# Another spread of the projection chunks over a head pair's steps, the output tensor as accumulator, and the output bias as a product

### Which function is being tuned?

```python
def _L0_xattn_ref(latents, context, ln_l_w, ln_l_b, ln_c_w, ln_c_b, Wq, Wkv, Wo, bo):
    ...
    lat = layernorm(latents, ln_l_w, ln_l_b)
    ctx = layernorm(context, ln_c_w, ln_c_b)
    q = (lat @ Wq).reshape(b, n, H, D).transpose(0, 2, 1, 3)
    kv = ctx @ Wkv
    k, v = jnp.split(kv, 2, axis=-1)
    ...
    attn = jnp.einsum('bhnd,bhsd->bhns', q, k) * scale
    attn = jnp.clip(attn, -11.0, 11.0)
    attn = jax.nn.softmax(attn, axis=-1)
    out = jnp.einsum('bhns,bhsd->bhnd', attn, v)
    out = out.transpose(0, 2, 1, 3).reshape(b, n, INNER)
    return out @ Wo + bo

def _L0_ffn_ref(x, Wg, alpha, ln_w, ln_b, fc1_w, fc1_b, fc2_w, fc2_b):
    ...
    top_vals, top_idx = jax.lax.top_k(logits, TOP_K)
    ...
    for e in range(Wg.shape[1]):
        hdn = _layernorm(xf, ln_w[e], ln_b[e])
        a = jax.nn.gelu(hdn @ fc1_w[e] + fc1_b[e], approximate=True)
        y = a @ fc2_w[e] + fc2_b[e]
        out = out + y * comb[:, e:e + 1]
    return out.reshape(b, s, h)

x = x + _L0_xattn_ref(_layernorm(x, axis=-1), ctx_1024, ...)
x = x + _L0_ffn_ref(_layernorm(x, axis=-1), ...)
```

### What does the change do?

The chunks of the next pair move to steps 2, 4, 5 and 7, and the fifth (second half of the values) moves to step 0 of its own pair. The output tensor, now with the 128 rows for padding, is the accumulator, and the copy at the end goes. The residual on GpSimd goes: x is loaded straight into the place of the residual sum, and the output bias is added by two products at the start of each first part of the output projection.

```diff
-    ctx_in, x_in, lat = tokens[:, 0:ST], tokens[:, ST:ST + NT], tokens[:, ST + NT:ST + 2 * NT]
+    ctx_in, lat = tokens[:, 0:ST], tokens[:, ST:ST + NT]
+
+    def x_of(b):
+        return x1[:, b * NT:(b + 1) * NT, :]
...
-    CHUNK_AT = {0: 0, 2: 1, 5: 2, 6: 3, 7: 4}
+    CHUNK_AT = {2: 0, 4: 1, 5: 2, 7: 3}
+    OWN_CHUNK = CHUNKS - 1
...
-            sp.wait_ge(residual_done, b + 1)
-            sp.wait_ge(lat_normed, b + 1)
             if b < LAST:
-                sp.dma_start(x_in, x_v[b + 1]).then_inc(x_loaded, 16)
+                sp.dma_start(x_of(b + 1), x_v[b + 1]).then_inc(x_loaded, 16)
...
-        def residual(b):
-            pool.wait_ge(x_loaded, b * 16 + 16)
-            pool.wait_ge(bo_in, 16)
-            if b == 0:
-                pool.wait_ge(w_lo_done, 3)
-            pool.tensor_tensor(x1[:, b * NT:(b + 1) * NT, :], x_in,
-                               bo_all[:].unsqueeze(1).broadcast_to([P, NT, D]), ALU.add).then_inc(residual_done, 1)
...
+            if j == 0 and pair > 0:
+                proj_hi_part(pair, OWN_CHUNK)
...
+        act.wait_ge(bo_in, 16)
+        act.activation(bo_parts[:], bo_all[:], ACT.Copy, scale=W_SCALE).then_inc(bo_hi_done, 1)
...
+            if j == 0 and pair > 0:
+                proj_lo_part(pair, OWN_CHUNK)
...
+                    if u == 4:
+                        dve.wait_ge(bo_hi_done, 1)
+                        lo_of(bo_low, bo_all[:], bo_parts[:], W_SCALE).then_inc(bo_lo_done, 1)
+                        dve.wait_ge(bo_lo_done, 1)
+                        dve.tensor_copy(bo_parts[P // 2:, :], bo_low[P // 2:, :]).then_inc(bo_done, 1)
...
+            if part == 0:
+                pe.wait_ge(bo_done, 1)
+                for i in range(2):
+                    pe.matmul(out[:, i * D:(i + 1) * D], bo_share[:], bo_parts[:], start=i == 0, stop=False,
+                              skip_group_check=True)
...
+            if j == 0 and pair > 0:
+                project(pair, OWN_CHUNK)
...
         sp.wait_ge(row_added, TILES * 16)
-        sp.dma_start(out.rearrange("b n d -> (b n) d").rearrange("(p r) d -> p (r d)", p=P),
-                     acc[0:TT * P, :].rearrange("(p r) d -> p (r d)", p=P)).then_inc(stored, 16)
-        sp.wait_ge(stored, 16)
...
-        T["acc"] = nc.dram_tensor("acc", ((TT + 1) * P, D), F32, kind="Internal").ap()
+        T["acc"] = out
...
-    out = nc.dram_tensor("out", (B, N, D), F32, kind="ExternalOutput").ap()
+    out = nc.dram_tensor("out", ((TT + 1) * P, D), F32, kind="ExternalOutput").ap()
```

More of the change, by code:

```diff
@@ L178, in attention_part @@
     o_rec = sb("o_rec", [P, 2, NT], F32)
+    bo_parts, bo_share = sb("bo_parts", [P, D], F16), sb("bo_share", [P, P], F16)
+    bo_low = T["xf"][:, 0, 0:P].bitcast(F16)
     attn = stage[:, 2048:2048 + 2 * NT * P].rearrange("p (r n i) -> p r n i", r=2, n=NT)
@@ L207, in attention_part @@
     rows_cleared = [sem(f"rows_cleared{b}") for b in range(B)]
-    bo_in, wg_in = sem("bo_in"), sem("wg_in")
+    bo_in, wg_in, bo_hi_done, bo_lo_done, bo_done = sem("bo_in"), sem("wg_in"), sem("bo_hi_done"), sem("bo_lo_done"), sem("bo_done")
     ident_done, pool_chain = sem("ident_done"), sem("pool_chain")
@@ L212, in attention_part @@
     ctx_stats_done, ctx_moments, ctx_root_done = sem("ctx_stats_done"), sem("ctx_moments"), sem("ctx_root_done")
-    residual_done, lat_normed, ctx_normed = sem("residual_done"), sem("lat_normed"), sem("ctx_normed")
+    lat_normed, ctx_normed = sem("lat_normed"), sem("ctx_normed")
     turned, affine_done, hi_copied, split_done = sem("turned"), sem("affine_done"), sem("hi_copied"), sem("split_done")
@@ L245, in ended_in @@
         items, pair = [], b * KI + m
+        if j == 0 and pair > 0:
+            items.append(("proj", pair, OWN_CHUNK))
         if pair + 1 < PAIRS and j in CHUNK_AT:
@@ L301, in on_sync @@
         acc_v = T["acc"][0:TT * P, :].rearrange("(b t p) d -> b p t d", b=B, p=P)
-        sp.dma_start(x_in, x_v[0]).then_inc(x_loaded, 16)
+        sp.dma_start(x_of(0), x_v[0]).then_inc(x_loaded, 16)
         sp.dma_start(ctx_in, ctx_v[0]).then_inc(ctx_loaded, 16)
@@ L413, in on_gpsimd @@
         context_root(0)
-        residual(0)
         for b in range(B):
             if b < LAST:
-                residual(b + 1)
                 latents_root(b + 1)
@@ L436, in latent_norm @@
                 act.wait_ge(x_root_done, b + 1)
-            ins = act.activation(lat[:, t, :], x_in[:, t, :], ACT.Identity, bias=x_shift[:, t:t + 1],
+            ins = act.activation(lat[:, t, :], x_of(b)[:, t], ACT.Identity, bias=x_shift[:, t:t + 1],
                                  scale=x_twice[:, t:t + 1])
@@ L566, in on_vector @@
         dve.memset(blank[:], 0.0).then_inc(consts, 1)
+        dve.memset(bo_share[:], 2 / P)
         def lo_of(out, full, hi, scale):
@@ L573, in x_stat @@
                 dve.wait_ge(x_loaded, b * 16 + 16)
-            dve.bn_stats(x_stats[:, t, :], x_in[:, t, :]).then_inc(x_stats_done, 1)
+            dve.bn_stats(x_stats[:, t, :], x_of(b)[:, t]).then_inc(x_stats_done, 1)
         def x_moment(b):
@@ L652, in output @@
             dve.wait_ge(y_ready, out_no(b, part, q) + 1)
-            dve.wait_ge(residual_done, b + 1)
+            dve.wait_ge(lat_normed, b + 1)
             if part > 0:
@@ L1018, in project_out @@
                         ins = pe.matmul(out[:, i * D:(i + 1) * D], attn_t[:, (0, 1, 0)[term], j, n * P:(n + 1) * P],
-                                        (wo_hi, wo_hi, wo_lo)[term][:, j], start=i == 0 and j == js[0] and term == 0,
+                                        (wo_hi, wo_hi, wo_lo)[term][:, j],
+                                        start=part > 0 and i == 0 and j == js[0] and term == 0,
                                         stop=j == js[-1] and term == 2, skip_group_check=True)
@@ L1109, in attention_part, with experts_part @@
     return (on_sync, on_gpsimd, on_scalar, on_vector, on_tensor), shared
-def experts_part(nc, A, T, W, sem, sb, shared, out):
+def experts_part(nc, A, T, W, sem, sb, shared):
     rows, acc, ident, vec_t, ps = T["rows"], T["acc"], T["ident"], T["vec_t"], T["ps"]
@@ L1153, in experts_part @@
         sem("h_ready"), sem("gelu_done"), sem("hid_hi_done"), sem("hid_done"), sem("hid_used"))
-    y_half_done, y_sum_done, y_done, row_added, stored = (
-        sem("y_half_done"), sem("y_sum_done"), sem("y_done"), sem("row_added"), sem("stored"))
+    y_half_done, y_sum_done, y_done, row_added = sem("y_half_done"), sem("y_sum_done"), sem("y_done"), sem("row_added")
     LATE = {0: [(5, 0), (5, 1)], 1: [(5, 2), (5, 3)], 2: [(6, 0), (6, 1)], 3: [(6, 2), (6, 3)], 4: [(7, 0), (7, 1)], 5: [(7, 2), (7, 3)]}
@@ L1205, in on_gpsimd @@
                                     y_out[:, t % Y_RING], None, compute_op=ALU.add).then_inc(row_added, 16)
-            pool.wait_ge(row_added, (t + 1) * 16)
+            if t + 1 < TILES:
+                pool.wait_ge(row_added, (t + 1) * 16)
     def on_scalar(act):
@@ L1448, in program @@
         T["rows"] = nc.dram_tensor("rows_by_expert", (E * REGION + SPARE * P, ROW_W), F32, kind="Internal").ap()
-        T["acc"] = nc.dram_tensor("acc", ((TT + 1) * P, D), F32, kind="Internal").ap()
+        T["acc"] = out
         W = Weights(A, T, sem)
         attention, shared = attention_part(nc, A, T, W, sem, sb)
-        experts, constants_on_gpsimd = experts_part(nc, A, T, W, sem, sb, shared, out)
+        experts, constants_on_gpsimd = experts_part(nc, A, T, W, sem, sb, shared)
         block = ctx.enter_context(nc.Block())
@@ L1499 @@
         aps[name] = nc.dram_tensor(f"in_{name}", a.shape, mybir.dt.from_np(a.dtype), kind="ExternalInput").ap()
-    out = nc.dram_tensor("out", (B, N, D), F32, kind="ExternalOutput").ap()
+    out = nc.dram_tensor("out", ((TT + 1) * P, D), F32, kind="ExternalOutput").ap()
     program(nc, aps, out)
     r = run_bass_kernel_spmd(nc, [arrays], core_ids=[0])
-    return r.results[0]["out"]
+    return r.results[0]["out"][0:TT * P].reshape(B, N, D)
```

### What does the profiler show before the change?

The page is one execution under the profiler, slowest core; times in us unless marked ns, Lnnn a source line. Parts: engine busy times, 40 slices in busy tenths (PEclk is TensorE's granted clock), DMA queues, the critical chain, the costliest instruction groups (busy, mean ns, idle before and its releaser), DMA issues.

```text
span 1044.1 us, 32599 instructions
## 1 busy us (share of the span) xinstructions
PE 925.1 (89%) x13102; PEld 655.7 (63%) x13102; DVE 903.2 (87%) x1620; ACT 804.3 (77%) x1276; POOL 174.2 (17%) x167
## 2 busy tenths in 40 slices
PE   3888999999899999989999999999426999999993
PEld 2456567676567766656776666666324777777772
DVE  6999999899999999999999999999776966666662
ACT  5688888988888897888989889888446866666661
POOL 3220000012200006120000420000341223223231
PEclk9999999999999999999999999999657999999997
DMA  7610000270000045000005500003665422323223
GB/s 269 160 35 2 2 3 2 74 193 22 3 2 2 2 134 138 22 2 2 2 2 159 134 22 2 2 2 103 212 223 163 85 46 48 49 48 47 46 38 101
DMA packets 52416, 67.99 MB, mean 65 GB/s; under 512 B 3424, under 2 KB 48240, under 8 KB 52112
## 3 DMA queue, kind: packets, MB, share of 16 engines
q1 hardware_dynamic: 44608, 56.12, 18.6%
q0 software_dynamic: 7232, 9.60, 5.8%
q10 hardware_dynamic: 432, 0.19, 0.1%
HBM read 35.90 MB, written 32.10 MB: 65 GB/s over the span
## 4 chain that ended last, share of the span: by engine, by line
DVE 46%; PE 36%; ACT 8%; issue 5%; POOL 2%; DMA 2%; SPq 0%; ACTq 0%; DVEq 0%; POOLq 0%
DVE space L634 18%; DVE space L629 9%; DVE w L569 7%; PE ps L1373 6%; PE ps L960 4%; ACT space L480 4%; PE ps L1364 4%; PE ps L1366 3%; PE ps L1365 3%; PE ps L1375 3%; PE ps L918 3%; PE ps L1018 2%; POOL rows_by_expert L409 2%; DVE space L642 2%; PE ps L924 2%
## 5 line engine op out<-in xcount | busy, mean ns | idle before, releaser
L480 ACT ACTIVATE space<-space 128x1024 f16<-128x1024 f32 x256 | 267.7, 1055 | 74.8 <-DVE space L629 74.1
L634 DVE SCALAR_TENSOR_TENSOR space<-space 128x1024 f16<-128x1024 f16 x256 | 313.4, 1226 | 12.7 <-ACT space L480 11.9
L473 ACT ACTIVATE space<-ps 128x1024 f32<-128x1024 f32 x256 | 247.3, 1022 | 14.9 <-PE ps L960 14.7
L977 PE MATMUL ps<-w,space 128*128 128x65 f16 x2048 | 201.1, 195 | 8.6 <-DVE space L634 8.4
L979 PE MATMUL ps<-w,space 128*128 128x64 f16 x2048 | 201.1, 193 | 0.0
L981 PE MATMUL ps<-spare,space 128*128 128x65 f16 x2048 | 200.7, 194 | 0.0
L977 PEld LDWEIGHTS ps<-w,space 128*128 128x128 f16 x2048 | 187.4, 98 | 16.0 <-DVE space L634 10.7
L979 PEld LDWEIGHTS ps<-w,space 128*128 128x128 f16 x2048 | 186.9, 99 | 4.4
L960 PE MATMUL ps<-w 64*128 64x512 f16 x1536 | 188.5, 378 | 0.5 <-ACT space L473 0.5
L981 PEld LDWEIGHTS ps<-spare,space 128*128 128x128 f16 x2048 | 187.0, 97 | 0.0
L629 DVE TENSOR_SCALAR space<-space 128x1024 f32<-128x1024 f32 x256 | 169.8, 701 | 4.3 <-ACT space L473 3.6
(11 more groups left out here) (175 smaller groups left out, 1470.0 us busy)
## 6 DMA issues: line engine op xcount, KB each, us to landing
rows_by_expert<-blank SPq DMA_DIRECT2D x32, 530.0 KB, 12.5
w_even<-in_L_ffn_fc_w SPq DMA_DIRECT2D x12, 512.0 KB, 4.5
w_odd<-in_L_ffn_fc_w SPq DMA_DIRECT2D x12, 512.0 KB, 5.5
xf<-rows_by_expert SPq DMA_DIRECT2D x39, 132.5 KB, 2.1
w_even<-in_ctx SPq DMA_DIRECT2D x4, 1024.0 KB, 7.3
space<-in_L_ffn_fc_w SPq DMA_DIRECT2D x8, 512.0 KB, 10.5
w_even<-in_x SPq DMA_DIRECT2D x4, 512.0 KB, 5.6
space<-in_L_xattn_Wkv SPq DMA_DIRECT2D x2, 1024.0 KB, 15.1
```

What stands on the lines that cost most here:

```text
L473: act.activation(expo[:, u % E_RING], ps[:, bank:bank + 2, :].rearrange("p a b -> p (a b)"), ACT.Exp, scale=DH ** -0.5, bias=math.log(LO_S ...
L480: act.activation(p_hi[:, u % P_RING], expo[:, u % E_RING], ACT.Copy, scale=1 / LO_SCALE).then_inc(hi_done, 1)
L634: dve.scalar_tensor_tensor(out=p_lo[:, u % P_RING], in0=p_hi[:, u % P_RING], scalar=-LO_SCALE, in1=expo[:, u % E_RING], op0=ALU.mult, op1= ...
L977: pe.matmul(o_ps(h, n, OW), p_hi[:, slot, w], vals[:, parity, st, h, 0:OW], start=st == 0 and n == 0, stop=False, skip_group_check=True)
```

### How long did it take before?

| what | value |
|---|---|
| time, median of 3 runs | 1047.66 us (1047.26 to 1049.63) |
| profiled execution, its own time | 1046.1 us |
| its span in the trace | 1044.1 us |
| TensorE busy (matmul) | 925.1 us, 89% |
| VectorE busy | 903.2 us, 87% |
| ScalarE busy | 804.3 us, 77% |
| GpSimd busy | 174.2 us, 17% |
| chain that ended last | VectorE 46%, TensorE 36%, ScalarE 8% |

### What did the forecast say?

It took VectorE to bound the attention stretch and the final copy to set the program's end. From 1047.7 us it subtracted 8.9 for the copy and 5 for the attention: 1034 us, between 1024 and 1040.

### Did it help?

The edit cost 2.5% of the run time.

The changed kernel takes 1073.13 us (median of 4 runs, 1072.34 to 1073.87) against 1047.46 us: ratio 1.0246, 95% interval 1.0227 to 1.0266. It is 25.7 us slower where 13.5 us less were forecast.

What follows compares the result with a forecast made beforehand.

Steps and rivals of the forecast that it cites:

- The copy at the end gives back 8.9 us: End of the program: without the accumulator's copy into the output it ends when the last scatter-add lands, 8.9 us less.
- VectorE bounds the attention and is idle for only some 20 us: Attention stretch, about 65 to 725 us: VectorE is the bound, idle near 20 us; a quarter, 5 us, comes back.
- The transposes of the attention result will no longer wait for the last split of values: Steps 6 and 7 of a pair: most of TensorE's 11.3 us of idle weight load in 320 us should go.
- The way to the other side: Steps 4 and 5: TensorE becomes last, VectorE starves for scores, 0.4 us more in 31 pairs, 1051 us; slower 0.03.
- The bias product and the missing residual on GpSimd are off the path: Output projection and GpSimd: 16 short bias products added to TensorE, residual leaves GpSimd; neither on the path, no time counted.

### Why was the prediction wrong?

The main cause of the slowdown is a third side product in steps 4 and 5, where two PSUM banks serve side products in turn. The new order puts both key chunks there; in 18 of 32 pairs a transpose or the routing's ranks stand between them, so the second key chunk takes the bank of the first, and TensorE stands still until ScalarE and VectorE have emptied it: 38.9 us of wait, 1.8 before. The attention stretch, from the normalization of the first pair's result to that of the last, grew from 678.0 to 714.0 us. With only the order changed, those items behind the second key chunk, the kernel took 1054.15 in place of 1073.13 us; with the items in step 6 it took 1042.62 us; with the old spread and all else of the change 1036.39 us.

- *The copy at the end gives back 8.9 us, nothing runs beside it, and the program ends when the last scatter-add lands.* Right in direction, too large: 4.9 us. GpSimd's closing drain ran beside the copy, 1035.4 to 1041.4 us. Without the copy it is what ends last: SyncE has seen the landing at 1067.4 us, the drain goes on until 1071.1, and the span ends at 1071.4.
- *VectorE bounds the attention and is idle for only some 20 us, so the new order gives back a quarter of that, 5 us.* This step failed: the new order cost 36.0 us of the stretch. Little idle time on the busiest engine limits what a new order can win, not what it can lose: VectorE's work stayed at 661 us (656 before) while its idle time went from 21.8 to 53.1 us. TensorE, ScalarE and VectorE all were busy for 87% or more of the stretch before, each depending on the others within a step. The sum had no term for waits that the new order makes, and the main one could be read from the kernel: which item is two before each item, in each pair. Even without a third item in steps 4 and 5 the new spread gave nothing back: with the items in step 6 the stretch took 683.4 us, 6.0 more than with the old spread. What costs these 6.0 us stays open.
- *The transposes of the attention result will no longer wait for the last split of values.* Right in this kernel: their weight loads waited 11.3 us for VectorE's splits in 320 us before and 3.5 us after. But it hangs on what else stands in steps 6 and 7: with the items moved to step 6 they waited 8.9 us again. No run shows that this wait was worth anything by itself.
- *The way to the other side: TensorE has too much to do in steps 4 and 5, 0.4 us in each of 31 pairs, 1051 us.* The right place, but only 18 pairs have the third item, the mechanism was secondary and the size a third. Load of 0.7 us, put back there in those pairs with no claim on a bank, cost 6.7 us in all; the third item with its claim on a bank cost 30.5 us (1073.13 against 1042.62 us with the items in step 6), 1.7 us in each of the 18 pairs. This way had 3 chances in 100, and it was the outcome.
- *The bias product and the missing residual on GpSimd are off the path.* Nothing speaks against it: with the old spread put back and the rest of the change kept, the stretch took 677.4 us, 678.0 before. The time up to the first normalization became 2.6 us shorter there, which the sum did not count; which part of the change gives it was not tried.

The Trainium skill, Perfetto Trace Analysis, section Matmuls, advises to let independent groups of matmuls rotate through different PSUM banks, so that one bank is emptied during the next group's matmuls. This case agrees: with two banks the wait of the third group was up to 3.3 us, and with a longer group in between, 1.47 in place of 0.66 us, and the order of the copies and splits changed with it, the kernel became 19 us faster.

### What carries over to other kernels?

Before moving side work in a kernel whose buffers are taken in turn, write down for each place which item took the same buffer last and when it is emptied; the rotation follows the order of all items, so a move breaks distances between items that were not touched (here a transpose that stayed in step 4). Where two items share a step and a third stands between them, order them so that the longest stands between a claim and its predecessor on that buffer (19 us here), or move one to a step with room (30.5 us). An engine that is busy 98% of the time tells how little can be won, and nothing about what can be lost.

### What did the hardware show unexpectedly?

Where TensorE stood still for a few us, its clock often fell as well, so part of the loss came in a second way. In the pair with the 3.27 us wait (the third of the second batch) the granted clock from one pair's normalization to the next was 0.88, full before, and the six products behind the wait took 2.74 us; the same six with the items in step 6 took 1.47 us (kernel with the items in step 6, TensorE's timeline):

```profile
267.97 1.47 PE L928 MATMUL ps<-space,w_odd 128*128 128x512 f16 x6
269.92 1.47 PE L928 MATMUL ps<-space,w_odd 128*128 128x512 f16 x6 [0.48 <-DVE w L612]
```

Single products of this line range from 376 to 634 ns after, so part of them ran at the lower of the two levels, 1.2 in place of 2.4 GHz; over the whole stretch the granted clock fell from 1.00 to 0.98.

The fall in that pair, kernel after (stretch and its length in us; busy us of PE, PEld, DVE, ACT, POOL; clock, DMA share, GB/s):

```profile
277.82:284.65 6.83, 5.98 (x58) 3.84 (x60) 5.27 (x9) 2.56 (x4) 0.00 (x0) 0.50 0.01 4
```

Leaving out the first and the last interval of the attention stretch, the clock of this kernel was at the lower level in six places, 23.9 us in all, all in pairs with a third item; before, nowhere. Those six pairs lost 19.1 of the 38.4 us that the 18 pairs lost, the other twelve 19.2. The fourth pair of a batch lost 1.5 us where the clock stayed up and 3.0 and 3.5 us where it fell for 3.4 us; the eighth 2.1 and 3.6 us. So about 1.5 us went with each 3.4 us at the lower level, and some 10 of the 38.4 us came through the clock: an estimate. With the items behind the second key chunk the clock was low there for 10.2 us.

Each of the six falls began while TensorE stood still for 2.07 to 3.27 us, or at most 1.4 us after it. But two stands, of 2.58 and 3.12 us, had no fall behind them, and with the old spread, as with the items in step 6, the clock fell once for 3.4 us with no stand over 0.3 us in the 8 us ahead. So that the stands bring the clock down is likely, not shown.

The Trainium skill, TensorE: Matmul & The Clock Gate, section A second HAM failure mode: psum-queue depth-cycling, tells of a kernel in which TensorE's short idle times between groups of matmuls, as it goes through the PSUM banks, let its clock swing between both levels. The trace agrees in part: 0.88 in this interval, and 0.93 in the same pair with the items behind the second key chunk, where the wait is 2.46 us; but with the old spread the clock also fell once without such a wait.

At the end, GpSimd's closing drain took 7.8 us where it followed the last scatter-add at once, and 6.0 us in the kernel before, where GpSimd first waited for that scatter-add to land. All kernels without the copy end with it: with the old spread put back the span ends 1035.8 - 1027.99 = 7.8 us from the start of the last scatter-add, as in the kernel after.
